# ScalarE copies a projection out of its PSUM bank ahead of the seventh exponential of a group, not behind the eighth

**Profiler page.** The page is one execution under the profiler, slowest core; times in us unless marked ns, Lnnn a source line. Parts: engine busy times, 40 slices in busy tenths (PEclk is TensorE's granted clock), DMA queues, the critical chain, the costliest instruction groups (busy, mean ns, idle before and its releaser), DMA issues.

```text
span 231.4 us, 5951 instructions
## 1 busy us (share of the span) xinstructions
PE 204.2 (88%) x1754; PEld 105.4 (46%) x1754; DVE 190.0 (82%) x767; ACT 146.6 (63%) x264; POOL 113.7 (49%) x220
## 2 busy tenths in 40 slices
PE   0599999998998898999989889899889888999993
PEld 0567668464333233333333333333333433479763
DVE  4889969758987999999999989999889847837611
ACT  2244463632249697888979869789599875840540
POOL 3534325192383766767526556635547847403000
PEclk9999999999999799999999999999999999999999
DMA  6653206566034212553112202220100050021411
GB/s 185 168 183 92 93 0 213 172 205 228 3 140 139 70 35 67 180 180 101 33 42 72 72 5 69 72 58 25 59 0 2 3 185 1 2 93 47 135 48 45
DMA packets 21059, 20.38 MB, mean 88 GB/s; under 512 B 2086, under 2 KB 19884, under 8 KB 21036
## 3 DMA queue, kind: packets, MB, share of 16 engines
q1 hardware_dynamic: 20208, 19.57, 26.9%
q10 hardware_dynamic: 828, 0.53, 0.8%
HBM read 12.52 MB, written 7.37 MB: 86 GB/s over the span
## 4 chain that ended last, share of the span: by engine, by line
PE 47%; DVE 28%; issue 11%; ACT 5%; POOL 3%; DMA 2%; DVEq 1%; POOLq 0%; SPq 0%; ACTq 0%
DVE PS L1275 13%; PE PS L906 11%; PE PS L884 10%; DVE nmax L1275 7%; PE PS L958 6%; PE PS L1016 5%; DMA x_sb<-in_L_attn_x 2%; PE PS L872 2%; PE PS L1043 2%; ACT PT L745 1%; DVE w1e L1210 1%; PE PS L1000 1%; PE PS L982 1%; PE PS L920 1%; DVE xn L1183 1%
## 5 line engine op out<-in xcount | busy, mean ns | idle before, releaser
L1275 DVE CUSTOM_DVE_ANT_0 PS<-PS,causal 128x512 f32<-128x512 f32 (+3 forms) x256 | 116.3, 523 | 8.2 <-PE PS L958 7.3
L745 ACT ACTIVATE PT<-PS 128x512 f32<-128x512 f32 x160 | 86.7, 593 | 11.5 <-PE PS L982 9.8
L617 POOL TENSOR_SCALAR_AFFINE_SELECT PT<-PT 128x512 f32<-128x512 f32 x64 | 39.4, 636 | 37.0 <-ACT PT L745 36.7
L958 PE MATMUL PS<-kb,qb 48*128 48x512 bf16 (+3 forms) x256 | 53.5, 304 | 4.2 <-DVE nmax L1275 1.6
L1016 PE MATMUL PS<-PT,v_st 128*32 128x256 f32 (+2 forms) x640 | 50.5, 392 | 3.8 <-ACT yT_raw L780 1.9
L982 PE MATMUL PS<-qb,kb 51*128 51x128 bf16 (+3 forms) x256 | 51.8, 304 | 0.3 <-ACT PT L745 0.2
L958 PEld LDWEIGHTS PS<-kb,qb 48*128 48x128 bf16 x256 | 17.6, 95 | 41.3 <-DVE nmax L1275 21.3
L1275 DVE DVE_READ_ACCUMULATOR2_ANT nmax<- 128x1 f32 x256 | 35.1, 137 | 0.0
L529 POOL TENSOR_TENSOR rstd<-var_eps,mhalf 128x4 f32<-128x4 f32 x12 | 12.9, 1072 | 37.4 <-DVE var_eps L1173 37.3
L906 PE MATMUL PS<-w2e,hT 128*128 128x128 f32 x256 | 31.2, 276 | 0.0
L906 PEld LDWEIGHTS PS<-w2e,hT 128*128 128x128 f32 x256 | 30.2, 192 | 2.1 <-issue 2.0
(11 more groups left out here) (99 smaller groups left out, 212.8 us busy)
## 6 DMA issues: line engine op xcount, KB each, us to landing
even_bc<-even_rows SPq DMA_DIRECT2D x8, 512.0 KB, 3.7
qb<-q_rows SPq DMA_DIRECT2D x32, 96.0 KB, 2.3
kb<-k_rows SPq DMA_DIRECT2D x32, 96.0 KB, 2.4
q_rows<-qp SPq DMA_DIRECT2D x4, 384.0 KB, 2.7
k_rows<-kp SPq DMA_DIRECT2D x4, 384.0 KB, 2.7
x_sb<-in_L_attn_x SPq DMA_DIRECT2D x4, 256.0 KB, 5.6
q_rows<-qp SPq DMA_DIRECT2D x4, 256.0 KB, 3.0
k_rows<-kp SPq DMA_DIRECT2D x4, 256.0 KB, 3.0
```

Of the source, the lines that this page charges most:

```text
L617: pool.affine_select(out=part, in_=part, compare_op=ALU.is_ge, fill=0.0, base=0, pattern=[[0, 4], [1, P]], channel_multiplier=-1).then_inc ...
L745: act.activation(PT[:, j % 2, c * 512:(c + 1) * 512], e_bank(j, c), ACT.Exp).then_inc(exp_done, 1)
L958: return pe.matmul(dst, rows_of(qb, hh, j, ROWS)[:, i * P:w], rows_of(kb, hh, j, ROWS)[:, 0:w])
L1275: return dve.tensor_tensor_reduce(out=src, in0=src, in1=causal[:, T - src.shape[1]:T], scale=-1.0, scalar=-NEG, op0=ALU.add, op1=ALU.min, ...
```

**Starting point.**

| what | value |
|---|---|
| median of three runs | 232.96 us |
| the profiled execution, time / span | 233.1 us / 231.4 us |
| TensorE matmul busy | 204.2 us, 88% |
| VectorE busy | 190.0 us, 82% |
| ScalarE busy | 146.6 us, 63% |
| GpSimd busy | 113.7 us, 49% |
| mean granted TensorE clock | 0.99 |

**Reference program.**

```python
x = x + 0.5 * ffn(layernorm(x), W1, W2, ...)   # hidden size 512, weights changed per batch by 16 tokens
x = x + attn(layernorm(x))
x = x + 0.5 * ffn(layernorm(x), W1, W2, ...)

def attn(x):
    q, k, v = split(x @ w_attn + b_attn)       # 16 heads of 8
    a = softmax(where(causal, q @ k.T / sqrt(8), -inf))
    return (a @ v) @ w_proj + b_proj
```

**Change tried.** In ScalarE's list of steps for each group, `proj_out` (which acts in the third group of a batch's four only) stands directly behind `proj_rows` and ahead of the exponentials of chunks 6 to 9, which are now one step. It stood between those of chunks 7 and 8. No instruction is added or taken away, and every other engine's program is as it was.

```diff
                     for n, step, args in ((2, exps, (range(0, 2),)), (QUADS, yq_rows, ()), (2, exps, (range(2, 4),)),
                                           (1, max_rows, ()), (2, exps, (range(4, 6),)), (QUADS + 1, proj_rows, ()),
-                                          (2, exps, (range(6, 8),)), (QUADS + 3, proj_out, ()), (2, exps, (range(8, 10),)),
+                                          (QUADS + 3, proj_out, ()), (2, exps, (range(6, 10),)),
                                           (3, y_out, ())):
```

**Effect.** Change in run time: -0.45%.

With the change the kernel takes 231.88 us (median of six runs, 231.65 to 232.15) against 233.02 us for the kernel before beside it (six runs, 232.68 to 233.14). The ratio is 0.9955, 95% interval 0.9942 to 0.9968. By the ratio the kernel is 1.05 us faster, with an interval of 0.75 to 1.35 us; the two medians differ by 1.14 us. The profiled execution took 231.91 us with a span of 230.2 us, 1.2 us less than before.

The account below looks back on a forecast made before the run. The prediction took VectorE's maxima to pace the kernel where the change acts, with a 0.46 us gap in each of two passes. Closing both gave 232.96 - 0.92 = 232.04 us; it predicted 232.05 us, range 231.8 to 232.6.

Parts of the forecast that it names:

- the copy fits into ScalarE's idle time: ScalarE ahead of the seventh exponential: the copy runs from 135.18 to about 135.9 us, inside 1.56 us idle, delaying nothing.
- The feared late start of the seventh exponential: ScalarE learns late of the projection: two exponentials slip about 0.5 us, time about 233.7 us; chance of slower 0.04.
- What the copy cost in the chain: ScalarE behind the eighth exponential: without the 0.60 us copy, the next pair starts 0.48 us earlier, yT's copy about 0.5 us.
- TensorE's 0.58 us of waiting for the bank: TensorE ahead of the last score matmuls: it sat idle 0.58 us until ScalarE had copied the projection.
- The bound on the last scores: TensorE's last score matmuls: start at about 137.42 us in place of 137.98, bounded by the eighth exponential's end.
- VectorE's gap closes and caps the gain at 0.46 us a pass: VectorE after the next group's first two chunks: its 0.46 us idle closes; no more is won, being busy afterwards.
- later stages pass it on, and only two passes count: Stages behind VectorE's maxima pass on 0.92 us; the arrangement runs at 137 and 169 us, the copy at 185 stays.

**Why the prediction was right, and where some of its steps were off.**

The main cause: the projection's copy, 0.60 us long, was taken out of a chain that ended in an idle stretch of VectorE, once in each of the loop's two passes, and put where ScalarE was idle for 1.56 us. The chain is ScalarE's seventh to tenth exponentials and its copy of yT (the product with v, on its way to being transposed), TensorE's matmuls and transposes that wait for yT, its next scores, and VectorE's maxima of them. Each pass became 0.48 us shorter (VectorE's first to fourth chunk start of the next group: 2.52 us before, 2.04 us after), 0.96 us in all. Measured were 231.88 us against 233.02 us, ratio 0.9955 (0.9942 to 0.9968), which is 1.05 us. The forecast was 232.05 us, 0.92 us less than before. Its sum came out partly by luck: two waits of 0.13 and 0.15 us a pass that it did not have cancel each other (second and third points below).

- **That the copy fits into ScalarE's idle time: right.** It ran from 135.06 to 135.66 us, behind the projection's matmuls and 0.46 us ahead of the seventh exponential, which was not delayed. With no copy at all in these two passes the kernel took 232.03 us, ratio 0.9963 (0.9949 to 0.9976), not told apart from the kernel with the copy there. The feared late start of the seventh exponential didn't happen. In both traces ScalarE takes its list in order: with the copy behind the eighth exponential, 1.56 us of idle time ahead of the seventh went unused, though the projection had ended in it. The Trainium skill, PSUM — Partial Sum Buffer, section Engine vs sequencer instructions, states that ScalarE's queue is strictly first in, first out; by that rule the place in the list decides, and the traces agree.

- **What the copy cost in the chain: the total right, the steps not.** The prediction had both exponentials behind the copy, and the copy of yT, about 0.5 us earlier. Counted from the start of the seventh exponential, the copy of yT moved from 2.59 to 2.08 us, as forecast, and the tenth exponential from 2.09 to 1.60 us, but the ninth only from 1.45 to 1.11 us, 0.34 us. With the copy gone it no longer waits for ScalarE but for its own scores from TensorE: it starts 0.62 us behind the eighth, where an exponential that waits for nothing starts 0.49 us behind the one before. That is 0.13 us a pass of new waiting. It was made up for by 0.15 us of old waiting that went away, that of the tenth exponential for scores that the bank held back. The Trainium skill, ScalarE: Activation LUTs, section What ACT_TABLE_LOAD costs, gives 186 ns + 0.833 ns per element for an operation with immediate scale and bias, less about 93 ns of overlap back to back. For 512 elements that is an estimate of 0.61 us alone and 0.52 us in a row; the trace has 0.60 and 0.49 us, so the overlap was a little larger here than the Trainium skill states.

- **How the chain ran: two paths, and both had to be shortened.** The prediction named ScalarE's own list and TensorE's 0.58 us of waiting for the bank in one breath. With the bank free early, but ScalarE occupied by a copy of the same size between the eighth and ninth exponentials, the kernel took 233.05 us, ratio 1.0004 (0.9995 to 1.0013): VectorE's 0.46 us was back. With ScalarE free, but the bank held until the ninth exponential's end, it took 233.16 us, ratio 1.0014 (1.0003 to 1.0026): VectorE idled 0.64 us. So neither path alone holds the gain, and moving the copy shortened both at once. Neither run copies the old state exactly. The inserted copy started 0.14 us later after the seventh exponential than the projection's copy had, since it waited for its own input; without that, freeing the bank alone would be worth about 0.14 of the 0.49 us a pass (an estimate from the traces, not run). The held bank came free 0.18 us later than before; without that, freeing ScalarE alone would be worth nothing, by the same kind of estimate. The bank's path was thus the longer one by about 0.15 us.

- **The bound on the last scores: wrong.** The prediction had them start at about 137.42 us, held by the eighth exponential's end. The kernel has them wait for the end of the seventh only. In the trace they start at 137.00 us, before the eighth exponential's end at 137.20 us and 0.88 us after the seventh's start, where it was 1.63 us before: TensorE gained 0.75 us, not 0.56 us. That did no harm. Before the change the tenth exponential started 0.46 us after these scores (137.98 to 138.44), so scores at the forecast 1.07 us would have let it start at about 1.53 us, and it started at 1.60 us, held by the ninth. The matmuls behind the copy of yT moved by 0.49 us (3.31 to 2.82 us after the seventh exponential), as forecast.

- **That VectorE's gap closes and caps the gain at 0.46 us a pass: right in size, wrong in the reason.** The gap was larger than its label. In the kernel before, the third chunk started 1.25 us after the second (140.14 to 141.39), where an undisturbed one follows by 0.65 us: 0.60 us to be had. The profile marks 0.46 us of it as idle; the other 0.14 us is the read of the maxima, which overlaps the next chunk when VectorE doesn't wait. After the change the distance is 0.77 us, so 0.12 us of waiting remained, and the gain was limited by the shortened chain, not by VectorE. VectorE's cap is there, a little further on: with the copy of yT left out as well, the matmuls behind it started another 0.61 us sooner, and VectorE's four chunks became only 0.10 us shorter (1.94 us), now at 0.65 us apart. The kernel took 231.75 us, ratio 0.9954, not told apart from the change.

- **That later stages pass it on, and only two passes count: right.** The profiled execution is 0.23 us ahead in front of the first moved copy (its first input landed 0.27 us sooner, which isn't the change's doing), 0.72 us behind it, 1.20 us after the second and 1.2 us at the end. That start explains why the spans differ by 1.2 us and the change is worth 0.97 us of it.

What other places for the third copy, at 184 us, would give wasn't tried.

**What to carry to other kernels.**

A short copy on an engine with plenty of idle time can still cost its full length if it stands at the wrong place in an in-order list: look for the idle stretch just ahead, check that its input is ready there, and follow what stands behind it to an engine that really waits. When two paths lead through one operation, a label on one of them ("0.58 us for the bank") doesn't say that shortening that path alone helps; compare the lengths of both, and expect the next wait in line to take a part (here 0.13 us, the ninth exponential's scores). A copy put in to hold an engine must also start when the one it stands for did: check what it waits for. Size the gain by start-to-start distances on the pacing engine, with and without the wait, and not by its idle label, and take the smaller of that and what the chain gives.

**What the runs showed that I had not expected.**

VectorE's idle label understates a wait behind a maximum with its read-out: 0.46 us marked, 0.60 us by the starts (1.25 us against 0.65 us), since the 0.14 us read-out is hidden under the next operation in an unbroken sequence. In the kernel that held the bank by a separate signal behind the ninth exponential, TensorE went 1.81 us after the seventh exponential's start. The ninth ended after 1.71 us, which leaves 0.10 us for the wait and the signal. And one stretch in a timeline, "2.20 us, x4", can hide a wait: the records of neighbouring exponentials overlap by 0.11 us, so a late start of 0.13 us leaves only about 0.03 us between them, and the view goes on counting. The start times of single instructions show it.
